# A fused two-layer tower with selective scans: decays of two blocks in three moved from PSUM to SBUF, a third side bank, and the gates' projection later

## What was changed

The decays of the two blocks that GpSimd weighs go into three SBUF tiles (dry) with a semaphore of their own; the first block keeps one PSUM bank, which it shares with the softplus. That bank saved becomes a third side bank. ScalarE computes the decays of the blocks 2, 4 and 4 beats ahead where it was 2, and GpSimd its input 3 ahead where it was 2. The three gate blocks of the in-projection move from beats 16 to 20 to beats 24 to 32, and the Silu over them is done with that of the next slot. The transposed input gets a tile of its own, and the expert gates' two small matmuls go through the outputs bank.

```diff
-LEAD, LAG = 2, 3
+LEAD, LAG = 3, 3
+
+EARLY = (2, 4, 4)
...
-IN, IN_COPY, CONV = (15, 17, 19, 16, 18, 20), (16, 18, 20, 17, 19, 21), (17, 19, 21)
+IN, IN_COPY, CONV = (15, 17, 19), (16, 18, 20), (17, 19, 21)
+
+GATES, GATES_COPY = (24, 28, 32), (25, 29, 33)
...
-SOFT = (29, 33, 39)
+SOFT = (31, 34, 40)
...
-    SIDE, DECAYS = 2, 2
+
+    SIDE, DECAYS, DRY = 3, 1, 3
     TAIL_UNITS = E + H
 
     TOGETHER = H // 2
-    OUTPUTS = E + H // TOGETHER
+    OUTPUTS = 2 + E + H // TOGETHER
...
+        dry = [sb(f"dry{x}", [P, N]) for x in range(DRY)]
...
-        xT = spare[:, :, :].rearrange("p m n -> p (m n)")[0:KC, 0:CH * N].rearrange("p (k n) -> p k n", n=N)
+        xT = sb("xT", [KC, CH, N])
...
-            turns += [("scan", x)] + [("soft", m) for m in range(MB) if SOFT[m] == x]
-        assert len(turns) == BEATS + MB and SLOTS * len(turns) % DECAYS == 0
+            turns += [("scan", x)] * (x % MB < DW) + [("soft", m) for m in range(MB) if SOFT[m] == x]
+        assert len(turns) == NS * DW + MB and SLOTS * len(turns) % DECAYS == 0
 
         def decays_bank(k, what):
+            if what not in turns:
+                n, m = divmod(what[1], MB)
+                return dry[((k * NS + n) * PW + m - DW) % DRY]
             return dA[(k * len(turns) + turns.index(what)) % DECAYS]
...
-            x = turns.index(what) - DECAYS
-            return (k if x >= 0 else k - 1,) + turns[x]
+            if what not in turns:
+                n, m = divmod(what[1], MB)
+                n, m = divmod((k * NS + n) * PW + m - DW - DRY, PW)
+                return n // NS, "scan", n % NS * MB + m + DW
+            k_, x = divmod(turns.index(what) - DECAYS, len(turns))
+            return (k + k_,) + turns[x]
...
-                if beat in IN:
-                    m = IN.index(beat)
+                if beat in IN + GATES:
+                    m = (IN + GATES).index(beat)
...
-                    from_xT(name + ("gate", 0), t_xT, lambda k: gate1_w[:, k, :], 32, turned(name, 0))
+                    if not numbering:
+                        for x, value in last_in_banks(part, i, turned(name, 0)):
+                            pe.wait_ge(free[x], value)
+                    pe.wait_ge(out_free, upto(i, 2 * OUTPUTS, t * OUTPUTS + 1))
+                    for k in range(CH):
+                        ins = pe.matmul(outputs[0:32, :], gate1_w[:, k, :], t_xT[0:KC, k, :], start=k == 0, stop=k == CH - 1)
+                    ins.then_inc(out_full, 1)
...
-                    tile, filled = fill(name + ("gate", 1), [name + ("gate", 0)])
+                    pe.wait_ge(out_free, upto(i, 2 * OUTPUTS, t * OUTPUTS + 2))
                     for b in range(SEQS):
-                        to = tile[:, b * E:(b + 1) * E]
+                        to = outputs[:, b * E:(b + 1) * E]
                         pe.matmul(to, g1[:, b * T:(b + 1) * T], gate2_w[:, :], start=True, stop=False)
                         ins = pe.matmul(to, ones[:, :], gate2_b[:, :], start=False, stop=True)
...
-                act.activation(decays_bank(k, ("scan", x))[:, :], delta[s][:, m, :], ACT.Exp, scale=decay[:, l, m, n:n + 1]).then_inc(exp_ready, 1)
+                act.activation(decays_bank(k, ("scan", x))[:, :], delta[s][:, m, :], ACT.Exp, scale=decay[:, l, m, n:n + 1]
+                               ).then_inc(exp_ready if m < DW else dry_ready, 1)
...
+                if beat in GATES_COPY:
+                    m = GATES_COPY.index(beat)
+                    copy(name + ("in", MB + m), gate[s][:, m, :])
                 if beat == SILU:
-                    emptied(*[name + ("in", m) for m in range(2 * MB)])
+                    ready = [name + ("in", m) for m in range(MB)]
+                    if k:
+                        r_, s_, _ = group_of(k - 1)
+                        ready += [(r_, (k - 1) % SLOTS, "in", MB + m) for m in range(MB)]
+                    emptied(*ready)
                     act.activation(u[:, :, :], u[:, :, :], ACT.Silu).then_inc(u_ready, 1)
-                    act.activation(gate[s][:, :, :], gate[s][:, :, :], ACT.Silu).then_inc(gate_ready, 1)
+                    if k:
+                        act.activation(gate[s_][:, :, :], gate[s_][:, :, :], ACT.Silu).then_inc(gate_ready, 1)
...
-                    copy(name + ("gate", 0), g1, 32, ACT.Relu, bias=gate1_b[:, 0:1])
+                    act.wait_ge(out_full, upto(i, 2 * OUTPUTS, t * OUTPUTS + 1))
+                    act.activation(g1, outputs[0:32, :], ACT.Relu, bias=gate1_b[:, 0:1]).then_inc(out_free, 1)
...
-                        k_, x = ahead(k, beat, 2)
-                        if part != "last" and k_ >= 0:
-                            decays(k_, x)
+                        for m in range(MB):
+                            k_, x = ahead(k, beat, EARLY[m])
+                            if part != "last" and k_ >= 0 and x % MB == m:
+                                decays(k_, x)
...
-                dve.wait_ge(exp_ready, upto(i, SLOTS * BEATS, k * BEATS + beat + 1))
+                if m < DW:
+                    dve.wait_ge(exp_ready, upto(i, SLOTS * NS * DW, (k * NS + n) * DW + m + 1))
+                else:
+                    dve.wait_ge(dry_ready, upto(i, SLOTS * NS * PW, (k * NS + n) * PW + m - DW + 1))
...
-                    tile, freed = take(name + ("gate", 1))
-                    logits = tile[:, 0:SEQS * E].rearrange("p (b e) -> p b e", e=E)
+                    dve.wait_ge(out_full, upto(i, 2 * OUTPUTS, t * OUTPUTS + 2))
+                    logits = outputs[:, 0:SEQS * E].rearrange("p (b e) -> p b e", e=E)
```

More of the change, by code:

```diff
@@ L230, in tower @@
         free = [sem(f"free{x}") for x in range(SIDE)]
-        exp_ready, in_ready, scanned, first_weighed, weighed, summed = map(
-            sem, ("exp_ready", "in_ready", "scanned", "first_weighed", "weighed", "summed"))
+        exp_ready, dry_ready, in_ready, scanned, first_weighed, weighed, summed = map(
+            sem, ("exp_ready", "dry_ready", "in_ready", "scanned", "first_weighed", "weighed", "summed"))
         y_free, h_moved, h_copied = map(sem, ("y_free", "h_moved", "h_copied"))
@@ L488, in attend @@
                 if a is not None:
-                    x, at_once = (a, 1) if count == E else (E + a // TOGETHER, TOGETHER)
+                    x, at_once = (2 + a, 1) if count == E else (2 + E + a // TOGETHER, TOGETHER)
                     if not numbering:
@@ L507, in experts @@
                 if beat == GATE:
-                    from_xT(name + ("gate", 0), t_xT, lambda k: gate1_w[:, k, :], 32, turned(name, 0))
+                    if not numbering:
[5 more added lines that the diff above has]
+                    ins.then_inc(out_full, 1)
                 if beat == GATE2:
-                    tile, filled = fill(name + ("gate", 1), [name + ("gate", 0)])
+                    pe.wait_ge(out_free, upto(i, 2 * OUTPUTS, t * OUTPUTS + 2))
                     for b in range(SEQS):
-                        to = tile[:, b * E:(b + 1) * E]
+                        to = outputs[:, b * E:(b + 1) * E]
                         pe.matmul(to, g1[:, b * T:(b + 1) * T], gate2_w[:, :], start=True, stop=False)
                         ins = pe.matmul(to, ones[:, :], gate2_b[:, :], start=False, stop=True)
-                    ins.then_inc(filled, 1)
+                    ins.then_inc(out_full, 1)
                 if beat in QK:
@@ L536, in experts @@
                 if beat in YT:
-                    pe.wait_ge(out_free, upto(i, 2 * OUTPUTS, t * OUTPUTS + E + 1))
+                    pe.wait_ge(out_free, upto(i, 2 * OUTPUTS, t * OUTPUTS + 2 + E + 1))
                     turn(name + ("yT", YT.index(beat)), mixed)
@@ L918, in before @@
                     m = IN_COPY.index(beat)
[L919 to L926, removed]
-                if beat == SILU:
-                    emptied(*[name + ("in", m) for m in range(2 * MB)])
+                    if m == 0:
+                        act.wait_ge(summed, upto(i, SLOTS * BEATS, (k - 1) * BEATS + MB))
+                    tile, _ = take(name + ("in", m))
+                    act.activation(u[:, m, :], tile[:, :], ACT.Identity, bias=conv_b[:, l, m:m + 1],
+                                   scale=conv_w[:, l, m, 3:4]).then_inc(tap_ready, 1)
+                if beat in GATES_COPY:
+                    m = GATES_COPY.index(beat)
+                    copy(name + ("in", MB + m), gate[s][:, m, :])
+                if beat == SILU:
+                    ready = [name + ("in", m) for m in range(MB)]
[3 more added lines that the diff above has]
+                    emptied(*ready)
                     act.activation(u[:, :, :], u[:, :, :], ACT.Silu).then_inc(u_ready, 1)
-                    act.activation(gate[s][:, :, :], gate[s][:, :, :], ACT.Silu).then_inc(gate_ready, 1)
+                    if k:
+                        act.activation(gate[s_][:, :, :], gate[s_][:, :, :], ACT.Silu).then_inc(gate_ready, 1)
                     act.preload_act_table_set(EXP_SET)
@@ L1175, in attend @@
```

(12 more changed lines are left out.)

## What the kernel has to compute

```python
xz = x @ in_proj_w
xr, res = jnp.split(xz, 2, axis=-1)
xc = conv_general_dilated(xr, conv_w, ...)            # depthwise, 4 taps, causal
xr = silu(xc + conv_b)
x_dbl = xr @ x_proj_w
dt, Bm, Cm = jnp.split(x_dbl, [DT_RANK, DT_RANK + D_STATE], axis=-1)
delta = softplus(dt @ dt_proj_w + dt_proj_b)
deltaA = exp(delta[..., None] * A)                    # the decays; A = -exp(A_log), 16 states
h = associative_scan(...)                             # h[t] = deltaA[t] * h[t-1] + delta*B*xr
y = einsum('bldn,bln->bld', h, Cm) + xr * D
return y * silu(res) @ out_proj_w
...
gate = softmax(relu(x @ Wg1 + bg1) @ Wg2 + bg2)       # of the experts
```

## Baseline

| | |
|---|---|
| time, median of 3 (lowest to highest) | 12490.66 us (12484.48 to 12498.81) |
| the profiled execution's own time, and its span | 12503.49 us, 12501.8 us |
| TensorE matmul busy | 10648.4 us (85%) |
| GpSimd busy | 9870.1 us (79%) |
| VectorE busy | 9124.6 us (73%) |
| ScalarE busy | 7060.9 us (56%) |
| DMA, mean rate | 68 GB/s |

### Its profile

One profiled execution on the slowest core, in us unless ns is written; L12 is line 12 of the kernel. 1 busy time (PEld: TensorE's weight loads), 2 busy tenths in 40 slices (PEclk: granted clock), 3 DMA queues, 4 the chain that ended last, 5 costly groups with the idle time before them and its releaser, 6 DMA issues. The chain is left out here.

```text
span 12501.8 us, 153816 instructions
## 1 busy us (share of the span) xinstructions
PE 10648.4 (85%) x33612; PEld 5566.8 (45%) x33612; DVE 9124.6 (73%) x12055; ACT 7060.9 (56%) x12654; POOL 9870.1 (79%) x9216
## 2 busy tenths in 40 slices
PE   5788888888888888888888888888888888888887
PEld 2244444444444444444444444444444444444446
DVE  6877777777777777777777777777777777777771
ACT  4555565655555555555555656556565555555553
POOL 6987887878878787887878878788787887878770
PEclk8898998989989899898989989899898998989986
DMA  3222222222222222222222222222222222222220
GB/s 80 81 72 66 74 70 68 72 66 71 70 69 72 64 73 68 71 73 64 73 65 74 70 68 72 66 72 71 68 73 65 71 71 67 73 65 73 66 67 3
DMA packets 493070, 855.83 MB, mean 68 GB/s; under 512 B 71002, under 2 KB 92224, under 8 KB 492000
## 3 DMA queue, kind: packets, MB, share of 16 engines
q1 hardware_dynamic: 485472, 830.98, 22.8%
q0 software_dynamic: 6528, 13.38, 0.7%
HBM read 825.20 MB, written 18.94 MB: 68 GB/s over the span
## 5 line engine op out<-in xcount | busy, mean ns | idle before, releaser
L717 POOL TENSOR_TENSOR state<-w,bw 128x512 f32<-128x512 f32 x4610 | 5798.9, 1272 | 42.7 <-DVE w L1156 38.9
L430 PE MATMUL y_sum<-state,ident 128*128 128x512 f32 x9216 | 5173.1, 669 | 306.9 <-POOL state L725 254.2
L725 POOL TENSOR_TENSOR state<-state,cw 128x512 f32<-128x512 f32 x3072 | 3905.2, 1271 | 1770.8 <-DVE state L1077 1759.6
L864 ACT ACTIVATE dA<-delta,decay 128x512 f32<-128x512 f32 x4610 | 3172.3, 690 | 2621.5 <-DVE state L1077 1534.2
L1077 DVE TENSOR_TENSOR_SCAN state<-dA,state 128x512 f32<-128x512 f32 x3072 | 3654.5, 1211 | 471.4 <-ACT dA L864 426.2
L430 PEld LDWEIGHTS y_sum<-state,ident 128*128 128x128 f32 x9216 | 1734.6, 210 | 1806.6 <-issue 1245.6
L1077 DVE TENSOR_TENSOR_SCAN dA<-dA,state 128x512 f32<-128x512 f32 x1536 | 1867.5, 1216 | 214.7 <-ACT dA L864 111.8
L404 PE MATMUL side<-spare,in_w 96*128 96x512 f32 x2328 | 1205.1, 643 | 189.2 <-DVE u L1142 166.6
L1142 DVE SCALAR_TENSOR_TENSOR u<-side,conv_w,u 128x508 f32<-128x508 f32 (+2 forms) x873 | 647.9, 742 | 758.2 <-ACT u L923 737.7
L1087 DVE TENSOR_TENSOR state<-dA,cw 128x512 f32<-128x512 f32 x1536 | 1063.0, 692 | 160.6 <-DVE dA L1077 0.5
L1169 DVE TENSOR_REDUCE least<-side 128x4 f32<-128x512 f32 x480 | 329.8, 687 | 822.5 <-PE side L558 761.6
(11 more groups left out here) (160 smaller groups left out, 11515.1 us busy)
## 6 DMA issues: line engine op xcount, KB each, us to landing
bw<-bc_dram SPq DMA_DIRECT2D x1539, 256.0 KB, 3.2
cw<-bc_dram SPq DMA_DIRECT2D x1537, 256.0 KB, 3.2
out_dram<-ht SPq DMA_DIRECT2D x32, 384.0 KB, 2.8
bc_dram<-x_dbl SPq DMA_DIRECT2D x97, 64.0 KB, 1.6
fetched<-in_emb_dram,rows_now POOLq DMA_INDIRECT x136, 3.6
in_w<-in_in_w_dram SPq DMA_DIRECT2D x1, 1152.0 KB
in_w<-in_in_w_dram SPq DMA_DIRECT2D x1, 576.0 KB
out_w<-in_out_w_dram SPq DMA_DIRECT2D x1, 576.0 KB
```

What stands on the lines that cost most here:

```text
L430: pe.matmul(y_sum[m][:, :], ident[:, :], state[n % HRS][:, m, :], start=False, stop=n == NS - 1).then_inc(summed, 1)
L717: pool.tensor_tensor(state[n % HRS][:, m, :], w[s][:, m, :], bw[row % ROWS][:, :], ALU.mult).then_inc(in_ready, 1)
L725: pool.tensor_tensor(state[n % HRS][:, m, :], state[n % HRS][:, m, :], cw[row % ROWS][:, :], ALU.mult).then_inc(weighed, 1)
L864: act.activation(decays_bank(k, ("scan", x))[:, :], delta[s][:, m, :], ACT.Exp, scale=decay[:, l, m, n:n + 1]).then_inc(exp_ready, 1)
```

## Expected

The prediction took GpSimd to bound the kernel: 9870 us busy plus 2580 us from scans with two SBUF inputs made 12450 us, and 1450 us of remaining idle time gave 13900 us, range 13200 to 14700.

## On the chip

The edit cost 11.0% of the run time.

The kernel now takes 13863.73 us (13861.85 to 13870.83) where it took 12488.7 us (12484.48 to 12498.81) beside it: 1375 us more, a ratio of 1.1101 with a 95% interval of 1.1082 to 1.112.

What follows compares the result with a forecast made beforehand.

Steps and rivals of the forecast that it cites:

- The sign: Whole kernel: slower, chance 0.87, read from the experts' convolution, 0.74 us after GpSimd has finished and 1.64 us beside it.
- The first term of the sum: GpSimd's path: 3072 scans at 0.84 us each add 2580 us to its busy 9870 us, so 12450 us without idle.
- The 0.37 us of overlap: Convolution beside a GpSimd multiply: 2.01 us in series, 1.64 us as a pair, so 0.37 us taken off each scan.
- The second term: GpSimd's idle time: of 2630 us before, a little over half stays, 1450 us.
- The third bank: Third side bank, aimed at GpSimd's waits in crowded stretches: shortens some of its 2630 us idle, no separate size given.
- The way to the other side: Scans beside GpSimd: they don't keep it waiting, a third of 1770.8 us of waits remains, about 11900 us; faster 0.11.

## Review

### Why the prediction was right

**The main cause.** The prediction was 13900 us, in 13200 to 14700; the kernel took 13863.73. The 1375 us come from the scans whose two inputs both lie in SBUF, which take turns with GpSimd's multiplies. With the move of the decays to SBUF alone, the kernel took 13815.4 us. With the whole change but two side banks it took 14092.9, and with the same two-bank program reading the first input of these scans from PSUM, 12628.67: 1464 us for the address of one operand. GpSimd's busy time went from 9870.1 to 12248.6 us with the change and back to 9870.4 with the PSUM operand.

**The sign came from one small group.** The prediction took it from the experts' convolution, the one large VectorE operation with two SBUF inputs: 0.74 us when GpSimd had finished and 1.64 beside it, with a GpSimd multiply at 1.70 instead of 1.27. It is two instructions, 32 times each, of 12055 on VectorE, and not among the costliest groups; the 1.64 us is the longest of the 32, their median is 1.19. What they showed held for the scan: 1.21 us became a median of 1.73, and a multiply that met one went from 1.27 to about 2.19.

**The first term of the sum, GpSimd's path.** Each scan was put at 1.21 - 0.37 = 0.84 us on GpSimd, 2580 us in all. Measured: 2378.5 us, 0.77 a scan. It came this near because two errors went against each other, which is luck. The 0.37 us of overlap was misread: it takes the convolution's 1.64 us for the time of a pair, 0.37 less than 1.27 + 0.74, but the multiply that it met had begun 0.36 us earlier, at 699.55 against 699.91:

```profile
699.55 1.45 POOL L725 TENSOR_TENSOR state<-state,cw 128x512 f32<-128x512 f32 x1
```

GpSimd's own time tells the price: its next multiply grew from 1.27 to 1.70 us, 0.43 for an operation of 0.74 alone, so 0.31 overlaps. After the change a scan beside a GpSimd without gaps cost 0.925 of its 1.21 us (two of them lengthened a state from 6.12 to 7.97 us), an overlap of 0.29. With 0.31 the term would have been 0.90 x 3072 = 2765 us. On the other side, the prediction let every scan meet a multiply; 2263 of GpSimd's multiplies took more than 2 us, about three for four scans. The multiplies grew by 2074.6 us in all (1204.2 and 870.4 in their two groups), and the other 304 us of GpSimd's busy time lie in its other, mostly short instructions.

**The second term, what stays of GpSimd's idle time.** The prediction kept a little over half of 2630 us, 1450; measured 1611.5. So the two terms erred by 200 us one way and 160 the other, and the sum, 12450 + 1450, is closer to 12248.6 + 1611.5 than either term deserved. Why about half stays shows in part when the move is made for one block of three: that kernel took 12832.06 us, only 339 more than before, because GpSimd's idle time gave back 904 of the 1232.9 us that its busy time grew by. For the second block it gave back 222 of 1211.7 more. The traces of the three kernels, compared state by state (1535 periods from GpSimd's first weighing of a state to that of the next), tell where. In the 728 states in which GpSimd had sat idle for less than 0.3 us before, nothing is given back: they take 0.93 us longer with one block moved, 1.89 with both. The other 807, which had gaps, took 347 us less in all with one block moved, and 56 less with both. So the gaps take the first block's load whole and less than half of the second's; why states with gaps got shorter than before, the runs don't show.

**What it credited too much.** The third bank was to shorten some of the idle time. It does, by 229 us (14092.9 without it, 13863.73 with it). But the rest of the change costs more than that, 277 us on top of the moved decays (13815.4 to 14092.9; 136 where the scans read PSUM), so that bank and rest together cost 48 us (13815.4 to 13863.73). Whether it is the later gates, the earlier decays and inputs or the one PSUM bank that the first block now shares with the softplus was not tried. That GpSimd's wait before its weighings fell from 1770.8 to 841.2 us is no sign of the bank either: with the decays moved alone it fell to 883.7.

**The way to the other side.** It asked that a scan leave GpSimd alone, and put that case at 11900 us. The trace refutes the condition: multiplies that met a scan took about 2.19 us where they took 1.27. Its price was also too low: with two side banks and the scans reading PSUM the kernel took 12628.67 us, and with the third bank's 229 us taken off, if that adds up, about 12400.

### What to carry to other kernels

Before an operand of VectorE is moved from PSUM to SBUF, see whether that gives the instruction two SBUF inputs beside a GpSimd that is busy with SBUF data. If so, charge most of its duration to GpSimd as well (here 0.925 of 1.21 us for each one that meets a GpSimd instruction), and look for a small group of that kind in the trace: how much longer GpSimd's own instruction gets beside it tells the price. Charge it against GpSimd's idle time by stretch: where GpSimd had no gap, all of it showed in the time here (0.93 us a state for one scan, 1.89 for two), and the gaps elsewhere took the first block's part and less than half of the second's.

### What was not expected

Turns aren't fair. The median scan waited half a microsecond, but one waited for eight multiplies in a row, and 16 of the 3072 took more than 3.6 us, most of them 7.4 us. This is the timeline of the kernel after, from 163 us (start, length; the second row is two scans, the first of which is the longest in the kernel, 10.832 us).

```profile
163.06 1.26 POOL L744 TENSOR_TENSOR state<-state,cw 128x512 f32<-128x512 f32 x1
163.13 11.95 DVE L1107 TENSOR_TENSOR_SCAN state<-dry,state 128x512 f32<-128x512 f32 x2 [0.41 <-POOL state L736]
164.29 2.48 POOL L736 TENSOR_TENSOR state<-w,bw 128x512 f32<-128x512 f32 x2
166.73 1.25 POOL L744 TENSOR_TENSOR state<-state,cw 128x512 f32<-128x512 f32 x1
167.95 1.26 POOL L736 TENSOR_TENSOR state<-w,bw 128x512 f32<-128x512 f32 x1
169.18 1.25 POOL L744 TENSOR_TENSOR state<-state,cw 128x512 f32<-128x512 f32 x1
170.40 2.48 POOL L736 TENSOR_TENSOR state<-w,bw 128x512 f32<-128x512 f32 x2
...
174.11 2.03 POOL L744 TENSOR_TENSOR state<-state,cw 128x512 f32<-128x512 f32 x1 [1.23 <-DVE state L1107]
```

The scan starts while a multiply is running, and seven more that begin after it run at full speed, until GpSimd has no work left at 172.88; only then does the scan finish, and the next weighing starts at 174.11. So GpSimd, as long as it has work, can keep a waiting VectorE out. Why one scan gets its turn after one multiply and another after eight, the traces don't show.

The turns also overlap. A scan of 1.21 and a multiply of 1.27 us would make 2.48 us in series, but a multiply that met a scan mostly took 2.19 us. The Trainium skill (SBUF — State Buffer, "SBUF: two separate sides") says that whichever of the two starts first gets the shared ports for its whole instruction and that the other fully blocks. The trace agrees in that a multiply takes either its 1.27 us or about 2.19, with only 79 of 7683 between 1.3 and 2 us. It differs in that some 0.3 us of each meeting isn't lost, and in that the scan above began before seven of the multiplies that ran ahead of it.
